# Stencil neighbours on other partitions, computed by the layer product instead of moved by DMAs

### What is the reference?

```python
# second layer: one of 8 weight matrices for each batch entry
W = weight[subject_id]; b = bias[subject_id]
x = x + (einsum('bnh,boh->bno', x, W) + b[:, None, :])
# third layer: a stencil over features (x) and tokens (y), reflected at the edges
yp_x = pad(y, ((0, 0), (0, 0), (1, 1)), mode='reflect')
lap_x = yp_x[:, :, :-2] - 2.0 * y + yp_x[:, :, 2:]
yp_y = pad(y, ((0, 0), (1, 1), (0, 0)), mode='reflect')
lap_y = yp_y[:, :-2, :] - 2.0 * y + yp_y[:, 2:, :]
x = x + (zX * lap_x + zY * lap_y + zR * y * (1.0 - y))
# fourth layer: three experts of width 2048, their outputs weighted by a softmax
```

### What was edited?

The missing neighbours of the OUTER chunks are computed instead of moved. The neighbour sum `x[left] + x[right]` of an outer feature is itself a product of the layer's input with the sum of two weight columns, so VectorE sums pairs of columns of the raw `W1` (identity included) into `side_raw`, scales them by `zx`, and splits them into high and low. TensorE makes two more output chunks of 128 features from them (`sides`), for the first part of the tokens after the first half of the layer product and for the rest after the second half. The bias of the two sums is made on chip from `b1` and two further gathers of it. `add_features` of the OUTER chunks then reads the sums from PSUM. The SyncE DMAs into `shift` go away. PSUM banks are assigned anew.

```diff
+        def sides(p):
+            if p == 0:
+                pe.wait_ge(side_lo_done, 1)
+                pe.wait_ge(x1_done, HALVES_AT[0, K - 1])
+                pe.wait_ge(std_done, 2)
+            else:
+                pe.wait_ge(x2_done, X2_AT[0, K - 1])
+            for k in range(K):
+                for n in range(SIDES):
+                    last = three_passes(pe, psum[:, SIDE_BANK[p][n], 0:PART_N[p]], side_hi[:, k, cols_of(n)], side_lo[:, k, cols_of(n)],
+                                        x1_hi[:, k, PART[p]], x1_lo[:, k, PART[p]], k == 0, k == K - 1)
+                    if k == K - 1:
+                        last.then_inc(side_group, 1)
...
         for h, free in enumerate((first_free, second_free)):
             for i in (INNER, OUTER):
                 by_chunk(W1, h, x1_hi, x1_lo, l1_block, CHUNKS_OF[i], x1_ready(h), lambda n: free(2 * i + n), l1_group)
+            sides(h)
...
             if u == 0:
+                pe.wait_ge(x2_done, X2_AT[1, CHUNKS_OF[INNER][1]])
+                pe.wait_ge(side_read, 1)
...
-        def load_shift(h):
-            c = HALF[h]
-            sp.wait_ge(x2_done, X2_AT[h, K - 2])
-            sp.dma_start(shift[0:1, 0, c], x[0:1, 1, c]).then_inc(shift_loaded[h][0], 16)
-            sp.dma_start(shift[P - 1:P, K - 1, c], x[P - 1:P, K - 2, c]).then_inc(shift_loaded[h][1], 16)
-            sp.wait_ge(x2_done, X2_AT[h, 0])
-            sp.dma_start(shift[0:P - 1, K - 1, c], x[1:P, 0, c]).then_inc(shift_loaded[h][1], 16)
-            sp.wait_ge(x2_done, X2_AT[h, K - 1])
-            sp.dma_start(shift[1:P, 0, c], x[0:P - 1, K - 1, c]).then_inc(shift_loaded[h][0], 16)
...
+        def side_weights():
+            dve.wait_ge(residual_added, K)
+            left, right = side_raw[:, :, 0:P], side_raw[:, :, P:2 * P]
+            src = raw_of(W1)
+            dve.tensor_tensor(left[:, :, 1:P], src[:, :, P + 1:2 * P], src[:, :, 3 * P:4 * P - 1], ALU.add)
+            dve.tensor_tensor(right[:, :, 0:P - 1], src[:, :, 2 * P:3 * P - 1], src[:, :, 1:P], ALU.add)
...
+        act.wait_ge(side_summed, 1)
+        act.activation(side_hi, side_raw, ACT.Identity, bias=no_bias[:, 0:1], scale=col("zx")).then_inc(side_hi_done, 1)
...
+        dve.wait_ge(side_hi_done, 1)
+        dve.scalar_tensor_tensor(out=side_lo, in0=side_raw, scalar=col("zx"), in1=f(side_hi), op0=ALU.mult, op1=ALU.subtract)\
+           .then_inc(side_lo_done, 1)
         n = wo_tile(0)
         wait_raw(dve, n)
         wait_slot_free(dve, n)
         dve.tensor_copy(w(n)[0][:], raw_of(n)[:]).then_inc(w_hi_done, 1)
...
         def add_features(p, i):
             at = CHUNKS[i], PART[p]
             dve.wait_ge(lap_b, LAP_AT[p, i])
+            if i == OUTER:
+                dve.wait_ge(side_group, SIDES * (p + 1))
+                for n, k in enumerate(CHUNKS_OF[OUTER]):
+                    ins = dve.scalar_tensor_tensor(out=x3[:, k, PART[p]], in0=psum[:, SIDE_BANK[p][n], 0:PART_N[p]],
+                                                   scalar=side_bias[:, n:n + 1], in1=x3[:, k, PART[p]], op0=ALU.add, op1=ALU.add)
+                ins.then_inc(side_read, 1)
+                return
...
-        beside(0, INNER)
+        beside(0)
         add_features(0, INNER)
         add_tokens(0, INNER)
-        beside(0, OUTER)
         x3_part(0, INNER)
         add_features(0, OUTER)
         add_tokens(0, OUTER)
         dve.wait_ge(x2_done, X2_AT[1, CHUNKS_OF[OUTER][1]])
-        beside(1, INNER)
+        beside(1)
         x3_part(0, OUTER)
         add_features(1, INNER)
         add_tokens(1, INNER)
-        beside(1, OUTER)
         x3_part(1, INNER)
```

More of the change, by code:

```diff
@@ L59 @@
 PART_OWN = (slice(OWN0, CUT), slice(CUT, W))
+PART_N = (CUT, W - CUT)
 PART_BANK = (slice(0, CUT - OWN0), slice(CUT - OWN0, NT))
@@ L126 @@
 INNER, OUTER = 0, 1
+SIDES = 2
 CHUNKS = (slice(1, K - 1), slice(0, K, K - 1))
@@ L131 @@
 L1_ORDER = CHUNKS_OF[INNER] + CHUNKS_OF[OUTER]
[L132 to L135, removed]
+W1_BANK = (dict(zip(L1_ORDER, (6, 3, 1, 4))), dict(zip(L1_ORDER, (6, 3, 0, 5))))
+SIDE_BANK = ((2, 7), (1, 4))
+HIDDEN_BANK = (6, 3, 2)
+Y_BANK = (7, 1, 4, 0)
+HEAD_BANK = 5
 REST_BANK = HIDDEN_BANK[0:2]
@@ L191, in program @@
     h_hi, h_lo = (cp_hi, co_hi), (cp_lo, co_lo)
+    side_hi, side_lo = co_hi[:, :, 0:SIDES * P], co_lo[:, :, 0:SIDES * P]
     wn1_hi, wn1_lo = w_hi[3][:, 0, :], w_lo[3][:, 0, :]
@@ L212, in program @@
     gated = sb("gated", [P, 2, NT])
+    side_raw = gated[:].rearrange("p a (b c) -> p (a b) c", b=K // 2)
     misc = sb("misc", [P, 2, W])
@@ L238, in program @@
     side = sb("side", [P, K])
-    rows, row_at = sb("rows", [P, 1 + QUARTERS], I32), sb("row_at", [P, 1 + QUARTERS], I32)
-    b1 = sb("b1", [P, K])
+    rows, row_at = sb("rows", [P, 1 + QUARTERS + SIDES], I32), sb("row_at", [P, 1 + QUARTERS + SIDES], I32)
+    side_rows, side_row_at = rows[:, 1 + QUARTERS:], row_at[:, 1 + QUARTERS:]
+    b1, b1_beside = sb("b1", [P, K]), sb("b1_beside", [P, SIDES, K])
+    side_bias, no_bias = sb("side_bias", [P, SIDES]), sb("no_bias", [P, 1])
     head_e = sb("head_e", [P, K])
@@ L289, in program @@
     l1_group, x2_done = sem("l1_group"), sem("x2_done")
-    shift_loaded = [[sem(f"shift_loaded{h}_{n}") for n in range(2)] for h in range(2)]
+    side_summed, side_hi_done, side_lo_done = sem("side_summed"), sem("side_hi_done"), sem("side_lo_done")
+    side_group, side_read = sem("side_group"), sem("side_read")
     side_done, right_done = sem("side_done"), sem("right_done")
@@ L378, in wait_raw_free @@
         wait_lo(engine, before)
+        if before == W1:
+            engine.wait_ge(side_summed, 1)
         if before >= MLP0:
@@ L442, in _ @@
             load(r)
-        def load_shift(h):
-            c = HALF[h]
-            sp.wait_ge(x2_done, X2_AT[h, K - 2])
-            sp.dma_start(shift[0:1, 0, c], x[0:1, 1, c]).then_inc(shift_loaded[h][0], 16)
-            sp.dma_start(shift[P - 1:P, K - 1, c], x[P - 1:P, K - 2, c]).then_inc(shift_loaded[h][1], 16)
-            sp.wait_ge(x2_done, X2_AT[h, 0])
-            sp.dma_start(shift[0:P - 1, K - 1, c], x[1:P, 0, c]).then_inc(shift_loaded[h][1], 16)
-            sp.wait_ge(x2_done, X2_AT[h, K - 1])
-            sp.dma_start(shift[1:P, 0, c], x[0:P - 1, K - 1, c]).then_inc(shift_loaded[h][0], 16)
[L456 to L460, removed]
+        for r in range(RAW_AT[wi_tile(0)], len(RAW)):
             load(r)
@@ L661, in _ @@
         weight_hi(wi_tile(1))
-        act.wait_ge(b1_loaded, 16)
+        act.wait_ge(b1_loaded, 16 * (1 + SIDES))
         for j in CHUNKS_OF[INNER]:
@@ L750, in _ @@
         pool.iota(rows[:, 0:1], [[0, 1]], base=0, channel_multiplier=1)
-        pool.iota(rows[:, 1:], [[P, QUARTERS]], base=0, channel_multiplier=1).then_inc(rows_counted, 1)
+        pool.iota(rows[:, 1:1 + QUARTERS], [[P, QUARTERS]], base=0, channel_multiplier=1)
+        pool.iota(side_rows, [[2, SIDES]], base=-1, channel_multiplier=1).then_inc(rows_counted, 1)
         for k in range(K):
@@ L762, in _ @@
             .then_inc(b1_loaded, 16)
+        for n in range(SIDES):
+            pool.indirect_dma_start(b1_beside[:, n, :], None, d["b1"], bass.IndirectOffsetOnAxis(ap=side_row_at[:, n:n + 1], axis=0))\
+                .then_inc(b1_loaded, 16)
         weight_lo(SOMA)
@@ L845, in _ @@
         dve.memset(eps[:, :], LN_EPS)
+        dve.memset(no_bias[:, :], 0.0)
         dve.memset(ones[:, :], 1.0).then_inc(dve_setup, 1)
@@ L944, in _ @@
         dve.wait_ge(labels_loaded, 16)
+        chain(dve.tensor_scalar(side_rows, side_rows, 0.0, float(P - 1), ALU.max, ALU.min))
+        settled()
+        dve.scalar_tensor_tensor(out=side_row_at, in0=labels[:, 0:1].to_broadcast([P, SIDES]), scalar=float(P), in1=side_rows,
+                                 op0=ALU.mult, op1=ALU.add)
         dve.scalar_tensor_tensor(out=row_at[:, 0:1], in0=labels[:, 0:1], scalar=float(P), in1=rows[:, 0:1],
                                  op0=ALU.mult, op1=ALU.add)
-        dve.scalar_tensor_tensor(out=row_at[:, 1:], in0=labels[:, 1:2].to_broadcast([P, QUARTERS]),
-                                 scalar=float(QUARTERS * P), in1=rows[:, 1:], op0=ALU.mult, op1=ALU.add).then_inc(rows_ready, 1)
+        dve.scalar_tensor_tensor(out=row_at[:, 1:1 + QUARTERS], in0=labels[:, 1:2].to_broadcast([P, QUARTERS]),
+                                 scalar=float(QUARTERS * P), in1=rows[:, 1:1 + QUARTERS], op0=ALU.mult, op1=ALU.add).then_inc(rows_ready, 1)
         chain(dve.tensor_copy(alpha_2[:, 0, :], alpha[:, 1:1 + D]))
@@ L1081, in _, with side_biases @@
         dve.tensor_tensor(t_lo[:, :, 0:EX], temporal[:, :, 0:EX], f(t_hi[:, :, 0:EX]), ALU.subtract).then_inc(t_lo_ex, 1)
+        def side_weights():
[4 more added lines that the diff above has]
+            dve.tensor_tensor(right[:, :, 0:P - 1], src[:, :, 2 * P:3 * P - 1], src[:, :, 1:P], ALU.add)
+            dve.tensor_tensor(left[:, :, 0:1], src[:, :, P:P + 1], src[:, :, P:P + 1], ALU.add)
```

(41 more changed lines are left out.)

### What does the profiler show before the change?

The page is one execution under the profiler, slowest core; times in us unless marked ns, Lnnn a source line. Parts: engine busy times, 40 slices in busy tenths (PEclk is TensorE's granted clock), DMA queues, the critical chain, the costliest instruction groups (busy, mean ns, idle before and its releaser), DMA issues.

```text
span 457.7 us, 5088 instructions; the slowest of 8 cores (451.0 to 457.7 us)
## 1 busy us (share of the span) xinstructions
PE 413.6 (90%) x2038; PEld 349.7 (76%) x2038; DVE 300.9 (66%) x434; ACT 150.3 (33%) x212; POOL 92.9 (20%) x70
## 2 busy tenths in 40 slices
PE   5967999766889629999999999999999999999997
PEld 4745788666889629888888888888888888888886
DVE  3799939999359656873737363676463644964757
ACT  2554461440666601423131233223130514040400
POOL 1624536568306660000000000000000000200000
PEclk9896899986779958999999999999999999999999
DMA  7990202003100000432222222242222222252002
GB/s 135 283 328 22 80 14 92 1 1 112 72 1 1 15 24 8 139 137 95 89 92 95 92 92 93 92 185 92 93 92 92 93 92 93 71 205 93 0 1 92
DMA packets 8799, 40.03 MB, mean 87 GB/s; under 512 B 1226, under 2 KB 2118, under 8 KB 4680
## 3 DMA queue, kind: packets, MB, share of 16 engines
q1 hardware_dynamic: 7448, 30.27, 19.8%
q0 software_dynamic: 1328, 9.44, 5.9%
HBM read 38.13 MB, written 1.05 MB: 86 GB/s over the span
## 4 chain that ended last, share of the span: by engine, by line
PE 69%; DVE 17%; DMA 6%; ACT 3%; SPq 2%; issue 1%; POOL 1%; DVEq 0%; ACTq 0%
PE psum L153 22%; PE psum L154 21%; PE psum L155 21%; DMA temporal<-x 4%; PE psum L1573 3%; DMA raw<-in_wg 2%; DVE x_prefix L1052 2%; DVE trace L1052 2%; DVE x_prefix L1038 2%; DVE trace L1038 1%; DVE trace L1062 1%; DVE soma L881 1%; SPq L433 1%; POOL w_lo L711 1%; DVE ctx_edge L908 1%
## 5 line engine op out<-in xcount | busy, mean ns | idle before, releaser
L153 PE MATMUL psum<-a_hi,w_hi 128*128 128x512 f32 (+4 forms) x572 | 215.8, 377 | 34.9 <-DVE a_lo L1163 13.2
L154 PE MATMUL psum<-a_lo,w_hi 128*128 128x512 f32 (+4 forms) x572 | 213.1, 373 | 0.0
L155 PE MATMUL psum<-a_hi,w_lo 128*128 128x512 f32 (+4 forms) x572 | 212.3, 371 | 0.0
L153 PEld LDWEIGHTS psum<-a_hi,w_hi 128*128 128x128 f32 x572 | 113.8, 199 | 54.9 <-POOL w_lo L711 13.0
L155 PEld LDWEIGHTS psum<-a_hi,w_lo 128*128 128x128 f32 x572 | 113.7, 199 | 17.8
L154 PEld LDWEIGHTS psum<-a_lo,w_hi 128*128 128x128 f32 x572 | 113.9, 199 | 17.1
L1192 DVE SCALAR_TENSOR_TENSOR a_lo<-psum,a_hi 128x512 fp32r<-128x512 f32 x48 | 32.8, 689 | 79.2 <-ACT a_hi L690 79.2
L690 ACT ACTIVATE a_hi<-psum 128x512 fp32r<-128x512 f32 x48 | 28.4, 598 | 145.8 <-PE psum L155 145.8
L485 ACT ACTIVATE w_hi<-raw 128x2048 fp32r<-128x2048 f32 x27 | 51.5, 1909 | 14.5 <-DMA raw<-in_swi 7.0
L1197 DVE TENSOR_TENSOR w_lo<-raw,w_hi 128x2048 fp32r<-128x2048 f32 x21 | 47.9, 2282 | 0.0
L728 POOL DMA_INDIRECT raw<-in_wi,row_at x4 | 3.8, 948 | 179.1 <-DVE x_prefix L1206 179.1
(11 more groups left out here) (203 smaller groups left out, 374.2 us busy)
## 6 DMA issues: line engine op xcount, KB each, us to landing
raw<-in_swi SPq DMA_DIRECT2D x8, 1024.0 KB, 4.8
raw<-in_swo SPq DMA_DIRECT2D x8, 1024.0 KB, 4.7
raw<-in_g SPq DMA_DIRECT2D x3, 1024.0 KB, 4.8
x_prefix<-in_xp SPq DMA_DIRECT2D x4, 256.0 KB, 8.5
raw<-in_wg SPq DMA_DIRECT2D x4, 256.0 KB, 8.6
raw<-in_wg SPq DMA_DIRECT2D x1, 1024.0 KB, 12.6
x<-in_xo SPq DMA_DIRECT2D x1, 1024.0 KB, 14.9
trace<-in_xt SPq DMA_DIRECT2D x1, 1024.0 KB, 13.9
```

Of the source, the lines that this page charges most:

```text
L153: pe.matmul(out, w_hi, x_hi, start=start, stop=False)
L154: pe.matmul(out, w_hi, x_lo, start=False, stop=False)
L155: return pe.matmul(out, w_lo, x_hi, start=False, stop=stop)
```

### How long did it take before?

| | before |
|---|---|
| time, median of 3 runs | 458.4 us (458.32 to 461.33) |
| span of the profiled execution, slowest core (core 6) | 457.7 us (cores: 451.0 to 457.7) |
| TensorE matmuls busy | 413.6 us, 90% of the span |
| VectorE / ScalarE / GpSimd busy | 300.9 / 150.3 / 92.9 us |
| chain that ended last | PE 69%, DVE 17%, DMA 6%, ACT 3% |
| of it, DMA `temporal<-x` (`shift` lives in `temporal`) | 4% |
| mean granted TensorE clock, core 6 | 0.944 |

### What was predicted before the run?

TensorE bounds the rest: the layer product ends near 156.2 + 1.0 + 5.8 = 163.0, the first expert product near 174.6 instead of 183.8, shifting everything by 9.2 us to 449.3 us, range 446.5 to 453.5.

### Faster or slower?

The edit saved 1.3% of the run time.

| | before | after |
|---|---|---|
| time, median of 4 runs | 458.88 us (458.32 to 461.33) | 453.36 us (451.41 to 454.3) |
| ratio | | 0.9869, 95% interval 0.983 to 0.9907 |
| span of the profiled execution, slowest core | 457.7 us (core 6) | 449.6 us (core 5) |
| spans of the eight cores | 451.0 to 457.7 us | 444.4 to 449.6 us |
| stage: first matmul of the layer product to first 512-column matmul | 39.3 to 39.5 us | 32.0 to 32.1 us in six cores, 32.8 and 34.4 in two |

The kernel is faster by 1.3%, 6 us by the ratio. The stage row is the one to judge by: it begins and ends with matmuls, the clock is full at its start, and the 274 us behind it are the same in both. It gives 7.3 us, the stretch ahead of it takes 1.2 us back, and 6.1 us are left.

A forecast was written before the change was run, and what follows sets the result against it.

The forecast's parts named there:

- both DMA waits go and the experts start at once: Between layer product and experts: VectorE's shift DMA waits, 8.63 and 3.19 us, vanish; first part's features come at about 157.5.
- the clock comes back: Layer product to experts: without the idle time, matmuls run at 0.12 us each instead of a clock near 0.53.
- 1.0 us is lost ahead of the layer product: Ahead of the normalisation: a 1,024-element VectorE pass for `side_lo`, about 1.3 us less some slack, put at 1.0 us.
- the slack that I took off: Ahead of the normalisation: part of the `side_lo` pass would be absorbed, so about 1.3 us became 1.0 us.
- 48 side matmuls take 5.8 us: Layer product: 24 matmuls in its middle and 24 behind it, 0.12 us each, add 5.8 us on TensorE.
- The step that failed: First expert product: 96 matmuls at 0.12 us, 11.6 us, starting at once and ending near 174.6 instead of 183.8.
- the outer addition of 3.62 us: VectorE after the layer product: one of two outer additions to `shift`, 3.62 and 0.70 us, that the change takes away.
- The way to the slower side that I named: Side and first expert matmuls: clock falls, 0.21 us each, layer product ends at 187.4, kernel about 462 us; no separate chance.

The follow-up runs named there:

- no DMAs: The kernel before without the shift DMAs, outer chunks adding the inner neighbour twice, so the result is incomplete: 453.35 us, ratio 0.989.

### Why was the prediction right in its direction and 4 us too hopeful?

I forecast 449.3 us (9.2 us off 458.4, which is 449.2), range 446.5 to 453.5, faster by over 1% with a chance of 0.87. Measured were 453.36 us, just inside the upper edge of the range, and a ratio of 0.9869.

The main cause of the gain: VectorE no longer waits for shift DMAs that ran on one engine of 16. TensorE stood idle for 13.1 us between the layer product and the experts, and the last of those DMAs took 16.25 us to land. In the kernel before with each DMA of 127 partitions cut into 112 and 15, and nothing else changed, a landing took 2.2 us and the stage from the layer product to the second expert product fell from 39.4 to between 33.1 and 33.7 us; with the change it fell to 32.1 us in six cores of eight, but 1.2 us of new work stands ahead of it. So the change gained by removing the slow DMAs, and computing the neighbours on TensorE was no better than moving them on more engines: the times were 0.9869 and 0.9855 of the kernel before, with intervals that overlap.

Point by point:

- That both DMA waits go and the experts start at once: right. The first expert matmul follows the last side matmul by 0.12 us.
- That the clock comes back: right in six of eight profiled cores. In the other two it fell again behind a new wait of 2.1 us and cost 0.8 and 2.3 us. I had no term for that.
- That 1.0 us is lost ahead of the layer product to the low part of the side weights: 1.2 us, right in kind and nearly in size. The pass took 1.28 us, as I had put it, although twice 0.76 us would have been 1.5; the slack that I took off was hardly there.
- That 48 side matmuls take 5.8 us: right as a duration, wrong as a price. With 36 of the 48 left out, the last operands from VectorE came only 1.7 us sooner, and the stage stayed at 31.9 to 32.8 us, as the clock fell behind a wait of 3.9 us and took 1.5 us or more back. With GpSimd's pass over the next weights moved to VectorE, the 36 cost 1.5 us of their 4.3, and against the kernel with the DMAs cut in two and the same pass moved all 48 cost 1.1 us (28.6 us of stage to 27.5). Most of the side matmuls stand where TensorE would have waited for the chain over ScalarE, GpSimd and VectorE.
- The step that failed: that the first expert product would be 96 matmuls without a wait, 11.6 us (11.5 at 0.12 us each). It took 14.9 us, with 3.3 us of new waits. I had counted the outer addition of 3.62 us as work that the change removes. Its twin of the same size took 0.70 us: the missing 2.9 us were no work, but VectorE standing beside GpSimd's pass over the next weights, which in the kernel before began at 163.52 and took 4.49 us. Behind the DMA wait I took that hold-up for the addition's own length. With the wait gone, the pass begins at 165.07 and strikes two VectorE passes that make the low part of the experts' input (`x3_lo`), which take 5.68 us instead of 1.31. With that weight pass moved to VectorE, where it takes 2.28 us, TensorE had no wait left and the stage took 28.6 us, 3.5 us less. That is the main error of the forecast: its sum held a stage of 29.3 us (from 144.3 + 1.0 to 174.6), and 32.1 us came out. Without the collision it was 28.6 us, 0.7 us under the sum.

The way to the slower side that I named, all side and expert matmuls at half clock, did not come: the granted clock of the slowest core was 1.00 from 135 us to the first new wait.

The rest of the difference is small. The stage and the stretch ahead of it give 6.1 us, the ratio of the times 6.0 us, the medians 5.5 us. The slowest core sets the time, and the cores of the two kernels differ by 5 to 7 us. Nearly all of that stands ahead of the layer product, which began between 136.8 and 144.3 us in the kernel before; up to 2.8 us of it lie in the stretch from `Wout` on (13.9 us in the quickest core, 16.7 in the slowest), where the granted clock differed (1.00 between 130 and 135 us in the first core, 0.63 in core 6), and the source of the rest stays open. So a difference of half a microsecond in the medians isn't explained by one cause here.

### What carries over to other kernels?

Before moving work to another engine because a transfer is slow, look at why it is slow: a rate of 22 to 25 GB/s at a DMA share of 0.07 is one engine of 16, and cutting 127 rows into 112 and 15 was worth as much as 48 matmuls with the passes that prepare them. With GpSimd's pass out of the way as well, the cut DMAs gave the shorter stage, 27.5 us to 28.6. A row that takes five times as long as its twin of the same shape was here not work that the change removed but a wait in disguise; ask what runs beside it, and whether it will be there when the wait ahead of it is gone. And judge a change of a few microseconds by a stage between two matmuls on all cores, where the eight cores agreed within 0.15 us in half of these kernels, while the times of one kernel spread by 1.4 to 4.8 us. Such a stage still holds what the clock did: with 36 side matmuls fewer it hid a gain of 1.7 us.

### What did the runs show of the hardware that I had not expected?

- SBUF to SBUF DMAs of 127 partitions with 1 KB each ran one packet after another, 47 ns apart, and the last of four landed after 16.25 us; cut into 112 and 15 partitions they landed in 2.2 and 2.3 us.
- One GpSimd pass of 2,048 elements (4.7 to 5.0 us) held up whichever VectorE pass with both inputs in SBUF came beside it, which took 4.07 to 5.68 us with the hold-up in it, in all four kernels that had both and no DMA wait ahead. The same subtraction takes 2.28 us on VectorE. In the kernel before, VectorE passes of one line took 0.69 us each beside such a pass when their first input was in PSUM, and 3.56 us when it was in SBUF.
- A copy held up too, with one input: in the kernel before VectorE's copy of four elements per partition at 103.85 us took 3.49 us beside such a GpSimd pass, and 0.41 to 0.46 us three times without one.
- TensorE's clock fell behind short waits. In the kernels with a wait of 3.9 to 4.5 us in this stage (no DMAs, split DMAs, a quarter of the side matmuls) it fell in every core, and cost 1.5 to 2.4 us of the stage. After the 2.1 us wait of the kernel with the change it fell in two cores of eight. In the three kernels whose waits in this stage were 1.2 us or less it was 1.00 in all cores from 140 to 185 us. The side matmuls, by filling time that TensorE would have waited, kept the wait short, and so the clock in six cores.
